# Splitting the rounding ladder of the first W2 pass around the next pair's multiply

### What is the reference?

```python
def bitlinear(x, W, b):
    w_scale = jnp.clip(jnp.mean(jnp.abs(W)), EPS, None)
    Wq = _ste(W, jnp.clip(jnp.round(W / w_scale), -1.0, 1.0) * w_scale)
    x_scale = jnp.clip(jnp.max(jnp.abs(x), axis=-1, keepdims=True), EPS, None)
    xq = _ste(x, jnp.clip(jnp.round(x * (QB / x_scale)), -QB - 1.0, QB) * (x_scale / QB))
    return jnp.einsum('bnd,hd->bnh', xq, Wq) + b
...
h = bitlinear(x, W1, b1)               # 1024 -> 4096
h = jax.nn.gelu(h, approximate=False)
return bitlinear(h, W2, b2)            # 4096 -> 1024
```

### Which lines change?

The multiply and Abs/Sign of a pair are taken out of `emit_uact`, which now only issues the loads, into `emit_ulad`. The ladder is cut in two: its first eight instructions (the two additions and the bits 64, 32 and 16) and its tail (the bits 8, 4, 2 and 1 and the two closing instructions). On VectorE the order was multiply of pair n+1, ladder of pair n; it becomes head of pair n, multiply of pair n+1, tail of pair n. The instructions themselves, the buffers and the waits on the loads are the same.

```diff
--- before.py
+++ after.py
@@ -1209,6 +1209,7 @@
     for gi, (d0, d1) in enumerate([(0, 1), (2, 3), (4, 5), (6, 7)]):
         if gi == 0:
             uacts = {}
+            udma = {}
             NPAIR = HC // 2
 
             def emit_uact(pr):
@@ -1233,14 +1234,17 @@
                 p.on("sync", lambda E, pr=pr, pf=pf: E.dma_start(
                     out=W2R[2 * pf + 1], in_=w2qsp[2 * pr + 1]),
                     inc=(srd, 16))
-                rdn = p.cnt[srd]
+                udma[pr] = (srd, p.cnt[srd])
+
+            def emit_ulad(pr):
+                pf = pr % 2
                 p.on("vector", lambda E, pf=pf: (
                     E.tensor_tensor(FUU[pf][:, 0:2048], FIN[pf][:, 0:2048],
                                     B127[:], ALU.mult),
                     E.tensor_tensor(FUU[pf][:, 2048:4096],
                                     FIN[pf][:, 2048:4096],
                                     B127[:], ALU.mult))[-1],
-                     wait=[(srd, rdn)], inc=("sDV", 1))
+                     wait=[udma[pr]], inc=("sDV", 1))
                 p.on("scalar", lambda E, pf=pf: (
                     E.activation(FIN[pf], FUU[pf], AF.Abs),
                     E.activation(FSG[pf], FUU[pf], AF.Sign))[-1],
@@ -1248,12 +1252,42 @@
                 uacts[pr] = p.cnt["sAC"]
 
             emit_uact(0)
+            emit_ulad(0)
             for pr in range(NPAIR):
                 pf = pr % 2
                 if pr + 1 < NPAIR:
                     emit_uact(pr + 1)
-                p.on("vector", lambda E, pf=pf: lad_dve2(E, pf),
+                p.on("vector", lambda E, pf=pf: (
+                    E.tensor_scalar(FIN[pf], FIN[pf], 128.0, None, ALU.add),
+                    E.tensor_scalar(FRHO[pf], FIN[pf], -127.5, None,
+                                    ALU.add),
+                    E.tensor_scalar(FUU[pf], FRHO[pf], 64.0, 64.0,
+                                    ALU.is_ge, ALU.mult),
+                    E.tensor_tensor(FRHO[pf], FRHO[pf], FUU[pf],
+                                    ALU.subtract),
+                    E.tensor_scalar(FUU[pf], FRHO[pf], 32.0, 32.0,
+                                    ALU.is_ge, ALU.mult),
+                    E.tensor_tensor(FRHO[pf], FRHO[pf], FUU[pf],
+                                    ALU.subtract),
+                    E.tensor_scalar(FUU[pf], FRHO[pf], 16.0, 16.0,
+                                    ALU.is_ge, ALU.mult),
+                    E.tensor_tensor(FRHO[pf], FRHO[pf], FUU[pf],
+                                    ALU.subtract))[-1],
                      wait=[("sAC", uacts[pr])], inc=("sDV", 1))
+                if pr + 1 < NPAIR:
+                    emit_ulad(pr + 1)
+
+                def dve_tail(E, pf=pf):
+                    for bit in (8.0, 4.0, 2.0, 1.0):
+                        E.tensor_scalar(FUU[pf], FRHO[pf], bit, bit,
+                                        ALU.is_ge, ALU.mult)
+                        E.tensor_tensor(FRHO[pf], FRHO[pf], FUU[pf],
+                                        ALU.subtract)
+                    E.scalar_tensor_tensor(FUU[pf], FRHO[pf], -1.0, FIN[pf],
+                                           ALU.mult, ALU.add)
+                    return E.scalar_tensor_tensor(FIN[pf], FUU[pf], -127.5,
+                                                  FSG[pf], ALU.add, ALU.mult)
+                p.on("vector", dve_tail, inc=("sDV", 1))
                 lad_vals[(0, pr)] = p.cnt["sDV"]
                 sh1 = "sH1a" if pf == 0 else "sH1b"
                 p.on("gpsimd", lambda E, pr=pr, pf=pf: E.dma_start(
```

### What does the profiler show before the change?

How to read it: one execution, slowest core, us unless ns; L and a number is a source line. 1 busy time by engine, 2 the same in 40 slices (tenths; PEclk the granted TensorE clock), 3 DMA queues, 4 the chain that set the end, 5 groups by cost and what they waited for, 6 DMA issues and landing times.

```text
span 2916.0 us, 14917 instructions; the slowest of 8 cores (2869.8 to 2916.0 us)
## 1 busy us (share of the span) xinstructions
PE 963.4 (33%) x3428; PEld 346.2 (12%) x3428; DVE 1431.6 (49%) x1188; ACT 579.9 (20%) x476; POOL 185.2 (6%) x180
## 2 busy tenths in 40 slices
PE   1672416355333010057786010100101001035744
PEld 0110002122110000023332000000000000012211
DVE  1000141533524557776666747677676676921011
ACT  0212232451443211122232020010110100000000
POOL 0000001000000000022321200000000000000000
PEclk9885558666665555579987555555555555568978
DMA  6754201000000000012233820100101101057866
GB/s 211 274 205 162 73 2 64 22 22 23 21 22 29 0 0 0 0 66 108 102 109 113 257 70 36 72 36 36 72 36 51 57 36 72 14 177 263 299 210 219
DMA packets 71847, 265.46 MB, mean 91 GB/s; under 512 B 7632, under 2 KB 8016, under 8 KB 64336
## 3 DMA queue, kind: packets, MB, share of 16 engines
q1 hardware_dynamic: 36896, 155.20, 15.3%
q0 software_dynamic: 18304, 67.12, 6.3%
q10 hardware_dynamic: 16560, 42.19, 4.4%
HBM read 214.15 MB, written 50.33 MB: 91 GB/s over the span
## 4 chain that ended last, share of the span: by engine, by line
DVE 44%; DMA 19%; PE 16%; ACT 10%; issue 7%; DVEq 2%; POOL 1%; SPq 1%; ACTq 1%; POOLq 0%
DVE X L100 19%; DVE Hh L100 11%; DVE SC L100 7%; PE PB L734 6%; DMA RB<-w2qsp 5%; DMA SC<-w2T 4%; ACT SC L100 3%; PE PB L1272 3%; PE PB L1312 3%; DMA M<-w2qsp 3%; ACT X L100 2%; DVE M L100 2%; PE PB L1066 2%; DMA out_img<-SC 2%; DMA SC<-xT 2%
## 5 line engine op out<-in xcount | busy, mean ns | idle before, releaser
L734 PE MATMUL PB<-Hh,WSB 128*128 128x512 bf16 x768 | 209.3, 445 | 239.9 <-POOLq L56 130.7
L100 DVE TENSOR_TENSOR SC<-PB,BS 128x512 f32<-128x512 f32 x160 | 110.7, 692 | 309.7 <-PE PB L1312 230.9
L100 DVE TENSOR_TENSOR X<-X 128x2048 bf16<-128x2048 bf16 (+1 forms) x120 | 206.8, 1723 | 14.8 <-PE PB L527 1.6
L1066 PE MATMUL PB<-Hh,W1Q 128*128 128x512 bf16 x512 | 128.9, 417 | 250.8 <-POOLq L56 223.4
L1272 PE MATMUL PB<-Hh,M 128*128 128x512 bf16 x128 | 46.0, 539 | 389.9 <-DVEq L56 389.9
L100 ACT ACTIVATE X<-X 128x4096 bf16<-128x4096 bf16 (+1 forms) x24 | 73.1, 3048 | 488.3 <-DVEq L56 487.3
L1272 PE MATMUL PB<-X,RB 128*128 128x512 bf16 x128 | 45.3, 531 | 365.1 <-DVEq L56 365.1
L100 DVE TENSOR_SCALAR X<-X 128x2048 bf16<-128x2048 bf16 (+1 forms) x145 | 139.0, 959 | 52.6 <-ACTq L56 35.7
L1066 PE MATMUL PB<-Hh,RB 128*128 128x512 bf16 x512 | 130.1, 420 | 26.5 <-DVEq L56 26.4
L100 ACT ACTIVATE X<-SC,CPF 128x512 bf16<-128x512 f32 x128 | 92.4, 722 | 215.7 <-DVEq L56 213.5
L1312 PE MATMUL PB<-X,M 128*128 128x512 bf16 x384 | 95.2, 396 | 120.6 <-DMA M<-w2qsp 118.9
(11 more groups left out here) (170 smaller groups left out, 1489.4 us busy)
## 6 DMA issues: line engine op xcount, KB each, us to landing
X<-h1qsp SPq DMA_DIRECT2D x96, 512.0 KB, 5.9
SC<-w1T POOLq DMA_DIRECT2D x32, 512.0 KB, 6.3
WSTG<-w1T SPq DMA_DIRECT2D x32, 512.0 KB, 4.1
h1sp<-X POOLq DMA_DIRECT2D x32, 512.0 KB, 3.0
WSTG<-wmodT SPq DMA_DIRECT2D x6, 2048.0 KB, 11.9
SC<-wmodT SPq DMA_DIRECT2D x12, 1024.0 KB, 9.2
SC<-w2T SPq DMA_DIRECT2D x12, 1024.0 KB, 7.9
M<-w2qsp ACTq DMA_DIRECT2D x48, 256.0 KB, 6.5
```

The source lines that it names most:

```text
L100: ins = f(*a, **k)
L734: E.matmul(PB[pp + gi][:, :], WSB[:, gi * 1024 + k * 128: gi * 1024 + (k + 1) * 128], ntile(Hh, k, j), start=(k == 0), stop=(k == KC - 1)),
L1066: E.matmul(PB[jp][:, :], w1q[hc % 4][:, k * 128:(k + 1) * 128], ntile(Hh, k, j), start=(k == 0), stop=(k == KC - 1)),
```

### How long did it take before?

| | |
|---|---|
| time, median of 3 runs | 2899.96 us (2898.73 to 2905.75) |
| profiled execution, its own time | 2917.65 us |
| span of its slowest core (core 7) | 2916.0 us |
| VectorE (DVE) busy | 1431.6 us (49%) |
| TensorE (PE) busy | 963.4 us (33%) |
| ScalarE (ACT) busy | 579.9 us (20%) |
| first W2 pass, load of pair 0 issued | at 1718.65 us |
| Abs and Sign of one pair on ScalarE | 7.33 us |
| VectorE's idle time before the multiplies of pairs 0 and 1 | 8.23 and 1.29 us |

### What was predicted before the run?

The prediction took VectorE to bound the first W2 pass, idling on loads. From 2900 us it took off 178 for stalls and added 3 for the first pair and 7 for store issues: 2732 us, range 2715 to 2765 us.

### What happened to the run time?

Change in run time: -5.7%.

The changed kernel takes 2737.93 us (median of 9 runs, 2732.86 to 2747.06) against 2906.04 us (10 runs, 2898.73 to 2917.95): ratio 0.9426, 95% interval 0.9407 to 0.9445, 168 us less.

The account below looks back on a forecast made before the run.

Parts of the forecast that it names:

- The length of the head: First W2 pass: eight ladder instructions of pair n, 13.9 us, fill the stall, so the load has just landed at the multiply.
- ScalarE under the tail: After the multiply, ScalarE's 7.3 us of Abs and Sign fit under the remaining ladder, some 24 us.
- The sum: Whole kernel: 2900 less 178 for stalls, plus 3 for the first pair and 7 for store issues, gives 2732 us.
- the whole 177.7 us of 14 stalls: VectorE's load stalls in the first W2 pass: 14 of 16, 177.7 of 187.2 us, can move.
- 2.7 us for the first pair: At the first pair, the multiply of pair 1 no longer hides in a ScalarE wait: about 2.7 us lost once.
- the store's issue would slow VectorE: At ladder ends, GpSimd's store issue meets busy VectorE; earlier 1.3 us became 2.23; 0.5 us a pair, 7 us taken.
- The way to the other side: Store issue starves until VectorE stops at the multiply; store and load take about 12 us, stalls return; about 2905 us.

### Why was the prediction right?

**Main cause.** The change gains its 168 us because VectorE no longer stands still for a load that could not start earlier. With two buffers, the load for pair n+1 waits until the matmuls of pair n-1 are done; VectorE had the multiply on that load next in its order and idled 187.2 us in 16 stalls, 12.7 us each on average without the first two. With eight ladder instructions of pair n put ahead of that multiply, one stall of 9.0 us is left, the first. Keeping the old order and giving the loads a third buffer took the 14 stalls away just as well (2730.7 us, ratio 0.9395, against 0.9426 for the change): the cause is the load's wait on the buffer, and the new order is one way to cover it.

**The length of the head: right.** The prediction set the head's 13.9 us against the chain of matmuls and load, and said the load would just have landed. With only four instructions ahead of the multiply VectorE stalled 6.9 us a pair and the kernel took 2819.99 us (ratio 0.970). There the multiply began 13.2 us after the ladder's end; in the changed kernel it begins 14.4 us after it (1811.92 to 1826.34). So the margin is about 1.2 us, and 1.1 us against the longest of the stalls before, 13.3 us.

**ScalarE under the tail: right.** The prediction had Abs and Sign, 7.3 us, fit under the rest of the ladder. In the change they run from 1829.15 to 1836.48 while VectorE goes on to 1853.03. With the multiply put behind the whole ladder, VectorE waited 7.84 us a pair for them and the kernel took 2848.59 us (ratio 0.9799).

**The sum: right in size, with one term put down to the wrong cause.** The prediction forecast 168 us less, from 2900 to 2732 us, and 168 us less was measured, from 2906.04 to 2737.93 us; the 6 us between 2732 and 2737.93 us lie in the time it started from. It took the whole 177.7 us of 14 stalls as gain and gave back 2.7 us for the first pair and 7 us because the store's issue would slow VectorE. The first pair cost about 3 us more (load of pair 0 to its store: 55.2 us before, 58.3 us after, medians of the cores). VectorE's instructions were not slowed at all. Those of the ladder, on pairs in X, by form (busy us, mean ns, idle us before), in the changed kernel from 1700 to 2395 us:

```profile
L100 DVE TENSOR_TENSOR X<-X 128x4096 bf16<-128x4096 bf16 x56 | 128.4, 2292 | 5.8
L100 DVE TENSOR_SCALAR X<-X 128x4096 bf16<-128x4096 bf16 x72 | 88.4, 1227 | 11.5 <-DVE Hh L100 4.5 <-DVE X L100 1.2
L100 DVE SCALAR_TENSOR_TENSOR X<-X 128x4096 bf16<-128x4096 bf16 x16 | 70.8, 4425 | 1.7
```

and in the kernel before, 1700 to 2560 us:

```profile
L100 DVE TENSOR_TENSOR X<-X 128x4096 bf16<-128x4096 bf16 x56 | 128.4, 2292 | 5.8
L100 DVE TENSOR_SCALAR X<-X 128x4096 bf16<-128x4096 bf16 x72 | 88.4, 1227 | 9.5 <-DVE Hh L100 2.7
L100 DVE SCALAR_TENSOR_TENSOR X<-X 128x4096 bf16<-128x4096 bf16 x16 | 70.8, 4425 | 2.0 <-DVE X L100 0.5
```

The means are equal to the nanosecond; those of the multiply are 1225 and 1226 ns. What cost the 7 us were hand-overs between blocks, groups of VectorE instructions that end with a signal to the other engines. A stall of 12.7 us on average (177.7 / 14) does not fall to nothing but to the 0.33 us that the hand-over to the multiply takes, 14 x 0.33 = 4.6 us; and the cut ladder has one block more a pair, a gap of 0.27 us where 0.1 us stood within the uncut ladder (5.8 us ahead of 56 instructions), 14 x 0.17 = 2.4 us. So 177.7 - 4.6 - 2.4 = 170.7 us, against 14 x (53.33 - 41.19) = 170.0 us measured from the first to the fifteenth store on the two slowest cores. The forecast gain came out to the microsecond by luck: a term that was not there (the slowed instruction, 7 us) and one that was left out (the hand-overs, 7.0 us) were of one size.

The instruction that the prediction took for the price of a store's issue, 2.23 us in the W2 stage ahead, stood behind this one, beside which the issue (1652.75 to 1655.08 us) had begun:

```profile
1652.49 1.28 DVE L100 TENSOR_SCALAR W1Q<-SC,WS2i 128x2048 bf16<-128x2048 f32 x1 [0.41 <-DVE X L100]
```

There the issue ran on for 1.31 us after that instruction's end and overlapped the next one, which took 2.23 in place of 1.28 us, by 1.19 us. In the changed kernel an issue ran on for only 0.13 us, and no instruction became longer. That the overlap makes the difference is likely but was not tested.

**The way to the other side: did not come.** It had the store starve until VectorE stopped at the multiply. The store's issues on GpSimd (ns, shortest / median / longest) before, core 7:

```profile
L1259 POOL DMA_DIRECT2D h1qsp<-Hh x8: 699/702/1059, 1773.8 to 2520.4; - x8
L1259 POOL DMA_DIRECT2D h1qsp<-X x8: 711/711/717, 1826.5 to 2558.9; - x8
```

and in the changed kernel, core 2:

```profile
L1293 POOL DMA_DIRECT2D h1qsp<-Hh x8: 1052/1059/1059, 1771.5 to 2348.1; - x8
L1293 POOL DMA_DIRECT2D h1qsp<-X x8: 713/1065/1068, 1812.6 to 2386.7; - x8
```

An issue grew by about 0.36 us and the store landed in 4.7 to 4.8 us (medians) in place of 4.4 us, still ahead of the matmuls' 5.9 us. Only two of the stage's load issues waited last for a store, 2.0 us together; before it was one, 1.1 us.

### What carries over to other kernels?

When an engine idles for a transfer that waits for a buffer, measure the chain from the buffer's last use to the landing, and put at least that much independent work of the same engine ahead of the consumer, while leaving behind it as much as the next engine needs: here 13.2 us ahead and 7.3 us behind. Where idle tiles allow, a third buffer removes the same stall with no reordering. In the sum, let a stall fall to the hand-over that remains, not to zero, and count each added block boundary.

### What did the runs show of the hardware?

The store's issue was held up by one kind of VectorE instruction and not by another: it took 1.06 us beside TENSOR_SCALAR, the first instruction of the head, and 0.71 us when the multiply (TENSOR_TENSOR) ran beside it, in the kernel with the multiply after the whole ladder. In the kernel before, 15 of the 16 issues took 0.70 to 0.72 us with VectorE idle beside them, and the one behind which a ladder began at once (pair 14, where no multiply is left) took 1.06 us. In the changed kernel the issue that began at 1812.56 us ended at 1813.62, 0.13 us after the TENSOR_SCALAR that had begun at 1812.26 and took 1.23 us.

The Trainium skill, "SBUF — State Buffer", section "Who interferes with whom", has a tensor_scalar that runs in a two-port mode and was issued first shut GpSimd out of a shared port for the whole instruction, and infers that a tensor_tensor is not in the way of descriptor writing. The trace agrees, with 1.06 against 0.71 us, though no row says in which mode the TENSOR_SCALAR ran. The Trainium skill, "SBUF — State Buffer", section "A bandwidth-pool intuition that's wrong (but worth ruling out)", has a transfer that GpSimd issues blocked until about 115 ns after the end of VectorE's instruction. The trace agrees in size, with the issue's end 0.13 us after VectorE's. The hold lasted one short instruction here, not until VectorE stood still: the issue got through although VectorE ran on.
